# A decoder layer on one core: SiLU by table on ACT, decay exponents by two full-array products, fillers on TensorE at both ends

**Profiler page.** One profiled execution on the slowest core, in us unless ns is written; L12 is line 12 of the kernel. 1 busy time (PEld: TensorE's weight loads), 2 busy tenths in 40 slices (PEclk: granted clock), 3 DMA queues, 4 the chain that ended last, 5 costly groups with the idle time before them and its releaser, 6 DMA issues.

```text
span 892.2 us, 21288 instructions
## 1 busy us (share of the span) xinstructions
PE 803.7 (90%) x7928; PEld 589.3 (66%) x7928; DVE 779.4 (87%) x2286; ACT 695.7 (78%) x1372; POOL 194.9 (22%) x237
## 2 busy tenths in 40 slices
PE   3899999999999999999999999999999999966431
PEld 3667677777777677777777776777777777634221
DVE  4565679999999999999999999999999999897755
ACT  2786788888889898898888898988888888754432
POOL 6300013121220313131212202131313121223121
PEclk9899999999999999999999999999999999998555
DMA  6311110211020211110210202011111101000000
GB/s 188 74 18 25 25 37 14 49 33 17 26 48 26 46 28 37 38 37 14 57 16 30 44 25 47 27 38 36 37 25 47 17 28 34 21 18 12 0 12 24
DMA packets 51586, 30.64 MB, mean 34 GB/s; under 512 B 40442, under 2 KB 42444, under 8 KB 51484
## 3 DMA queue, kind: packets, MB, share of 16 engines
q1 hardware_dynamic: 51052, 28.17, 13.8%
q10 hardware_dynamic: 432, 1.11, 0.4%
HBM read 16.68 MB, written 4.19 MB: 23 GB/s over the span
## 4 chain that ended last, share of the span: by engine, by line
PE 51%; DVE 26%; ACT 10%; issue 6%; SPq 2%; POOL 1%; DMA 1%; ACTq 0%; POOLq 0%; DVEq 0%
PE pM L2384 6%; PE pP L2334 5%; PE pP L2336 4%; PE pP L2335 4%; DVE fa L1778 3%; DVE hm L1795 3%; PE pDec L2371 3%; DVE fa L1780 2%; PE pDec L2368 2%; DVE u L1786 2%; ACT L771 2%; DVE ML L1658 2%; DVE conv L1604 2%; PE pC L2507 2%; PE pC L2478 2%
## 5 line engine op out<-in xcount | busy, mean ns | idle before, releaser
L2334 PE MATMUL pP<-xn_hi,G_hi 128*128 128x256 f32 x512 | 157.9, 308 | 1.0 <-ACT P L746 1.0
L746 ACT ACTIVATE P<-pP 128x512 f32<-128x512 f32 x256 | 148.1, 598 | 11.6 <-PE pP L2336 10.5
L2335 PE MATMUL pP<-xn_lo,G_hi 128*128 128x256 f32 x512 | 144.0, 281 | 0.0
L2336 PE MATMUL pP<-xn_hi,G_lo 128*128 128x256 f32 x512 | 143.8, 281 | 0.0
L2384 PE MATMUL pM<-P,xnT 128*64 128x512 f32 x512 | 133.7, 597 | 0.3
L2334 PEld LDWEIGHTS pP<-xn_hi,G_hi 128*128 128x128 f32 x512 | 97.3, 190 | 18.0 <-issue 10.3
L2335 PEld LDWEIGHTS pP<-xn_lo,G_hi 128*128 128x128 f32 x512 | 97.7, 191 | 3.2 <-issue 0.7
L1658 DVE TENSOR_TENSOR ML<-pM,Lm 128x512 f32<-128x512 f32 x128 | 87.6, 684 | 14.0 <-PE pM L2384 11.6
L2336 PEld LDWEIGHTS pP<-xn_hi,G_lo 128*128 128x128 f32 x512 | 97.2, 190 | 0.0
L604 POOL TENSOR_TENSOR rs_c<-ve_c,half_pow 128x4 f32<-128x4 f32 x48 | 48.5, 1011 | 197.8 <-DVE nm_c L1750 100.9
L595 POOL TENSOR_TENSOR u<-u,fa 128x512 f32<-128x512 f32 x32 | 40.8, 1276 | 226.3 <-ACT u L846 226.3
(11 more groups left out here) (240 smaller groups left out, 2055.2 us busy)
## 6 DMA issues: line engine op xcount, KB each, us to landing
v_nat<-vT SPq DMA_DIRECT2D x256, 32.0 KB, 2.1
x_in<-in_x SPq DMA_DIRECT2D x16, 256.0 KB, 2.8
x_res<-in_x SPq DMA_DIRECT2D x16, 256.0 KB, 2.6
ctxT<-in_ctx_t SPq DMA_DIRECT2D x16, 256.0 KB, 3.0
out_x<-x SPq DMA_DIRECT2D x16, 256.0 KB, 2.0
P<-in_wc ACTq DMA_DIRECT2D x2, 512.0 KB, 6.6
P<-in_wb SPq DMA_DIRECT2D x2, 512.0 KB, 9.0
fa<-in_w_t SPq DMA_DIRECT2D x1, 256.0 KB
```

Source lines behind the costliest of these rows:

```text
L746: act.activation(P[:, half, 2 * pair:2 * pair + 2, 0:w], pP[k % 2][:, 0:2 * w].rearrange("p (h l) -> p h l", h=2), ACT.Copy).then_inc(p_co ...
L2334: pe.matmul(dst, w_hi, x_hi, start=True, stop=False)
L2335: pe.matmul(dst, w_hi, x_lo, start=False, stop=False)
L2336: return pe.matmul(dst, w_lo, x_hi, start=False, stop=True)
```

**Timings so far.**

- time, median of 3 runs: 896.4 us (895.97 to 896.45)
- the profiled execution: 894.32 us, its span 892.2 us
- PE busy: 803.7 us, 90% of the span
- DVE busy: 779.4 us, 87%
- ACT busy: 695.7 us, 78%
- POOL busy: 194.9 us, 22%
- mean granted TensorE clock: 0.953 of full speed

**Reference program.**

```python
x = layernorm(x + attn(x))            # a state-space block with 16 heads, and a memory
x = layernorm(x + xattn(x, ctx))      # cross attention on 64 context positions, with a mask
x = layernorm(x + ffn(x))             # quantised, 512 hidden channels, a conv of 3 taps, SiLU

# inside attn
xn   = rmsnorm(x) * norm_w
val, gate, B, C, dt = split(xn @ w_in.T)
val  = silu(causal_conv4(val) + conv_b)
ld   = softplus(dt + dt_bias) * -exp(A_log)
cum  = cumsum(ld)                                  # by head, along the positions
L    = where(l >= m, exp(cum[l] - cum[m]), 0)      # 64 x 64 for each head
Y    = ((C @ B.T) * L) @ val + D_skip * val
out  = (Y * silu(gate)) @ w_out.T
out  = out + 0.5 * memory_read(out) @ w_read.T     # a decayed, causal product of out with itself
return x + out

# inside ffn
h = silu(depthwise_conv3(act_quant(x) @ w1q.T) + conv_b)
return act_quant(h) @ w2q.T                        # one scale for each position, over 512 channels
```

**Patch.** What it does:

- **SiLU on ACT.** The three Tanh activations become Silu activations that write the result; the DVE steps on L1614, L1630 and L1786 and the POOL steps on L595 and L596 are gone, and the constants lose their factors. `conv` gets a buffer for each half and `fa` one for each of the four blocks; room comes from buffers that are now shared (`xs` is `x_in`, `x3` is `r3`, `sc` lies in `vv`, `hm` in `fa`).
- **Decay by two products.** The own term is one product of 512 columns with a bank `cum_diag`, in which block hh holds the rows of head hh alone; the blocks are put there by 16 small transfers a batch on SP (`move_cum`, eight for each half of the units). The other term is one product of the whole array, for which POOL writes `cum2`, the sums once for each half of the heads (`spread_cum`, two steps a batch).
- **Fillers.** `warm(bank, count)` issues products of a constant into a bank that nobody reads: 37 of them in the first batch, 110 in the tail, in eleven places.
- **Order.** The lists of all engines and of SP's queue are written anew.

```diff
-        xs = sb("xs", [128, T, 128])
+        xs = x_in
-        cum3 = [sb(f"cum3_{i}", [128, GS, L], BF16) for i in range(2)]
-        conv = sb("conv", [128, GS, L])
+        cum3 = sb("cum3", [CUM_ROWS, GS, L], BF16)
+        cum_diag = sb("cum_diag", [128, GS, HH, L], BF16)
+        conv = sb("conv", [128, JJ, GS, L])
-        own_head = sb("own_head", [128, HH, 128], BF16)
-        negR = sb("negR", [128, 2, HH * L], BF16)
+        cum2 = [sb(f"cum2_{i}", [128, GS, 2, L], BF16) for i in range(2)]
+        own_half = sb("own_half", [128, 128], BF16)
+        negR = sb("negR", [128, HH * L], BF16)
-        fa = sb("fa", [128, 2, GS, L])
+        fa = sb("fa", [128, FB, GS, L])
...
# SP
+            def move_cum(n, half):
+
+                sp.wait_ge(a_read.sem, a_read.at(n, A_CT))
+                if n == 0:
+                    sp.wait_ge(s_pool0, 12)
+                sp.wait_ge(dec_mm.sem, dec_mm.unit(FIRST_UNIT[n] + HALF * half - GS + HALF - 1))
+                mine = slice(HALF * half, HALF * half + HALF)
+                for hh in range(HH):
+                    sp.dma_start(cum_diag[hh:CUM_ROWS:HH, mine, hh, :], cum3[hh:CUM_ROWS:HH, mine, :])\
+                      .then_inc(cum_moved[half].sem, 16)
             def body(g):
-                load_x(g + 2)
-                load_c(g)
-                move_v(g + 1)
-                store(g - 3)
+                load_c(g - 1)
+                load_x(g + 1)
+                move_v(g)
+                move_cum(g, 0)
+                move_cum(g, 1)
+                store(g - 4)
# POOL
-            def ffn_silu(d, c):
-                pool.wait_ge(f_tanh.sem, f_tanh.at(d, c + 1))
-                silu(ch_u, d, u[:, c, 0:late_width(d)], flat(fa[:, c % 2, 0:late_seqs(d), :])).then_inc(u_most_ready.sem, 1)
+            def spread_cum(n):
+
+                pool.wait_ge(a_read.sem, a_read.at(n, A_CT))
+                pool.wait_ge(dec_mm.sem, dec_mm.at(n - 2, UNITS))
+                for h2 in range(2):
+                    last = pool.tensor_scalar(cum2[n % 2][0:CUM_ROWS, 0:seqs_in(n), h2, :], cum3[:, 0:seqs_in(n), :],
+                                              sel[:, HH + h2:HH + h2 + 1], None, ALU.mult)
+                last.then_inc(cum_spread.sem, 1)
# ACT
-                act.activation(vT[n % 2][:, jj, 0:width(n)], flat(conv[:, 0:seqs_in(n), :]), ACT.Tanh, scale=0.5)\
-                   .then_inc(val_tanh.sem, 1)
+                act.activation(vT[n % 2][:, jj, 0:width(n)], flat(conv[:, jj, 0:seqs_in(n), :]), ACT.Silu)\
+                   .then_inc(vT_ready.sem, 1)
-                act.activation(gT[n % 2][:, jj, 0:width(n)], pA[:, 0:width(n)], ACT.Tanh, scale=0.5).then_inc(gate_tanh.sem, 1)
+                act.activation(gT[n % 2][:, jj, 0:width(n)], pA[:, 0:width(n)], ACT.Silu).then_inc(a_read.sem, 1)
             def place_cum(n):
 
                 act.wait_ge(a_mm.sem, a_mm.at(n, A_CT))
-                act.wait_ge(dec_mm.sem, dec_mm.at(n - 2, UNITS))
-                if n == 0:
-                    act.wait_ge(s_pool0, POOL_SETUP)
-                act.activation(flat(cum3[n % 2][0:CUM_ROWS, 0:seqs_in(n), :]), pA[0:CUM_ROWS, 0:width(n) // 2].bitcast(BF16), ACT.Copy)\
+                act.wait_ge(cum_spread.sem, cum_spread.at(n - 1, 1))
+                for moved in cum_moved:
+                    act.wait_ge(moved.sem, moved.at(n - 1, 16 * HH))
+                act.activation(flat(cum3[:, 0:seqs_in(n), :]), pA[0:CUM_ROWS, 0:width(n) // 2].bitcast(BF16), ACT.Copy)\
                    .then_inc(a_read.sem, 1)
-                if c >= 2:
-                    act.wait_ge(u_most_ready.sem, u_most_ready.at(d, c - 1))
-                act.activation(fa[:, c % 2, 0:late_seqs(d), :], seqs(ffn_bank(d, c)[:, 0:late_width(d)]), ACT.Identity,
+                act.activation(fa[:, c, 0:late_seqs(d), :], seqs(ffn_bank(d, c)[:, 0:late_width(d)]), ACT.Identity,
-                act.activation(u[:, c, 0:late_width(d)], flat(fa[:, c % 2, 0:late_seqs(d), :]), ACT.Tanh, scale=0.5)\
-                   .then_inc(f_tanh.sem, 1)
+                act.activation(u[:, c, 0:late_width(d)], flat(fa[:, c, 0:late_seqs(d), :]), ACT.Silu)\
+                   .then_inc(u_ready.sem, 1)
# DVE
-            def value_silu(n, jj):
-                dve.wait_ge(val_tanh.sem, val_tanh.at(n, jj + 1))
-                v = vT[n % 2][:, jj, 0:width(n)]
-                dve.scalar_tensor_tensor(v, v, 1.0, flat(conv[:, 0:seqs_in(n), :]),
-                                         ALU.add, ALU.mult).then_inc(vT_ready.sem, 1)
-            def gate_silu(n, jj):
...
-            def ffn_silu(d, c):
...
-                dve.wait_ge(x3_ready.sem, x3_ready.at(d - 1, 1))
+                dve.wait_ge(stored.sem, stored.at(d - 1, 16))
# PE
+            def warm(bank_of, count):
+
+                for _ in range(count):
+                    pe.matmul(bank_of[:, :], warm_src[:, 0:1].broadcast_to([128, 128]),
+                              warm_src[:, 0:1].broadcast_to([128, 512]), start=True, stop=True)
             def decay(g, s):
...
                 if s == 0:
-                    pe.wait_ge(a_read.sem, a_read.at(g, A_CT))
+                    pe.wait_ge(cum_spread.sem, cum_spread.at(g, 1))
...
-                for hh in range(HH):
-                    pe.matmul(pDec[:, L * hh:L * hh + L], own_head[:, hh, :], cum3[g % 2][:, s, :],
-                              start=(hh == 0), stop=False)
-                for h2 in range(2):
-                    last = pe.matmul(pDec[64 * h2:64 * h2 + 64, :], cum3[g % 2][:, s, :], negR[:, h2, :],
-                                     start=False, stop=True)
-                last.then_inc(dec_mm.sem, per_unit(g))
+                if s % HALF == 0:
+                    pe.wait_ge(cum_moved[s // HALF].sem, cum_moved[s // HALF].at(g, 16 * HH))
+                pe.matmul(pDec[:, :], own_half[:, :], flat(cum_diag[:, s, :, :]), start=True, stop=False)
+                pe.matmul(pDec[:, :], flat(cum2[g % 2][:, s, :, :]), negR[:, :], start=False, stop=True)\
+                    .then_inc(dec_mm.sem, per_unit(g))
```

More of the change, by code:

```diff
@@ L345, in build @@
         p_copied = sig("p_copied", H)
+        cum_spread = sig("cum_spread", 1)
+        cum_moved = [sig(f"cum_moved{i}", 16 * HH) for i in range(2)]
         dec_mm = sig("dec_mm", UNITS)
@@ L1029, in fill @@
-                copy_x1T(0)
+                gate_silu(2, 0)
+                copy_queries(0)
+                gate_silu(2, 1)
+                decay_exp(1, 5)
+                attention_exp(0)
+                place_cum(2)
                 copy_p(2, 0, 3)
-                copy_queries(0)
-                gate_tanh_step(2, 0)
+                decay_exp(1, 6)
+                copy_weights(0)
                 copy_p(2, 0, 4)
+                place_v(2, 0)
+                decay_exp(1, 7)
                 copy_p(2, 0, 5)
-                rms_apply(3)
@@ L1069, in fill @@
+                copy_p(2, 1, 4)
+                conv_bias(3, 0)
+                decay_exp(2, 4)
+                copy_memory_values(1)
+                copy_p(2, 1, 5)
+                ffn_bias(0, 1)
+                ffn_silu(0, 0)
+                copy_p(2, 1, 6)
+                value_silu(3, 0)
+                ffn_silu(0, 1)
+                ffn_bias(0, 2)
+                hidden_abs(0, 0)
+                hidden_abs(0, 1)
                 conv_bias(3, 1)
-                copy_memory_values(1)
@@ L1206, in drain @@
-            def drain():
+            def drain():
+                third_apply(9)
+                softplus_parts(12)
+                decay_exp(11, 2)
+                softplus_log(12)
+                copy_p(11, 1, 2)
+                copy_out(10)
+                copy_p(11, 1, 3)
+                copy_xq_hi(9)
+                decay_exp(11, 3)
+                ffn_bias(9, 0)
+                conv_bias(12, 0)
+                copy_p(11, 1, 4)
+                decay_exp(11, 4)
+                copy_memory_values(10)
+                copy_p(11, 1, 5)
+                ffn_bias(9, 1)
+                copy_p(11, 1, 6)
+                ffn_silu(9, 0)
+                value_silu(12, 0)
+                ffn_silu(9, 1)
+                ffn_bias(9, 2)
@@ L1387, in drain @@
-                copy_p(14, 1, 6)
+                ffn_bias(12, 1)
+                ffn_silu(12, 0)
+                ffn_silu(12, 1)
+                copy_p(14, 1, 6)
+                hidden_abs(12, 0)
+                ffn_bias(12, 2)
+                value_silu(15, 0)
+                conv_bias(15, 1)
                 copy_p(14, 1, 7)
-                decay_exp(14, 4)
-                ffn_bias(12, 2)
+                ffn_silu(12, 2)
+                first_apply(13)
                 copy_p(15, 0, 0)
+                ffn_bias(12, 3)
@@ L1392, in drain @@
+                value_silu(15, 1)
+                copy_x1T(13)
                 copy_p(15, 0, 1)
[L1393 to L1404 removed]
@@ L1602, in conv_taps @@
                 for back in range(1, K_CONV):
-                    late = conv[:, 0:seqs_in(n), back:]
```

(18 more changed lines are left out.)

1932 lines of the change are left out of this document (910 added, 1022 removed).

**Forecast.** The prediction took DVE as the bound before and ACT after. From 894.3 us it subtracted 28.3 (steady stretch), 2 (fill) and 11.5 (tail), giving 852.5; 2.1 for the median made 854.6 us, own range 844 to 866, overall 836 to 884.

**Outcome.** Change in run time: -1.8%.

The changed kernel takes **879.1 us** (median of 4, 878.6 to 880.9) against 896.2 for the kernel before: 0.982 of its time, 95% interval 0.981 to 0.983. The forecast was 854.6. The profiled executions have spans of 876.8 and 892.2 us, so 15.4 us have to be found, where the forecast had 41.8.

What follows compares the result with a forecast made beforehand.

Steps and rivals of the forecast that it cites:

- Floors 45.57 (ACT), 45.35 (DVE): Steady stretch: the busy times per period taken as limits; with 1.1 us added for mutual waits, a period of 46.7 us.
- PE is the bound after all: Rival, steady stretch: PE sets the period, so only 0.7 us a period is won, 874 us; chance 0.08.
- VectorE as the bound before: Steady stretch of the kernel before: DVE, busy 47.33 us a period, is the bound, with ACT 6.2 us below.
- VectorE and ACT after: Steady stretch: DVE loses six steps of 0.60 us, to 45.35 us a period; ACT rises from 42.77 to 45.57.
- Table loads: Steady stretch, ACT: four a batch instead of two, 1283 ns each, about 1.40 us in cost, no drain behind.
- Decay step: Steady stretch, PE: two products take 0.48 us instead of 0.57, 0.7 us a batch less, counted as nothing.
- The new chain: Steady stretch: eight transfers before the first decay step take 6.9 us, hidden by 8.5 us of ACT work; cost nothing.
- decay transfers come late: Rival, steady stretch: transfers queued on SP behind move_v's second half, 3.2 us late every batch, 900 us; chance 0.07.
- Fill: To 184 us: 2 us less; fillers win at most 5.5, against a decay chain up to 6.9 longer and extra loads.
- Tail: From 800 us: 11.5 us less, from clock 6, POOL 1.3, taps 4.1, last norm 1.45, minus 1.3.
- The move of the last norm: Tail, DVE: last_norm(14) moves ahead of the taps, where DVE waits anyway, and wins 1.45 us.
- the fillers do harm: Rival, tail: 38 fillers ahead of ffn_down(14) delay the last batch's quantise some 8 us, 868.6 us; chance 0.10.

Runs made afterwards that it cites:

- own_products: The changed kernel with the old form of the decay's own part, eight small products per sequence and no transfers: 879.1 us.
- one_move: The changed kernel with one transfer per half of a batch instead of eight, the own part of seven of eight heads left out: 862.8 us.
- before_pe_light: The kernel before, without the third product of each head pair (correction by the low part of the weights): 886.9 us.
- tanh: The changed kernel with Tanh in the place of Silu in three places, so ScalarE loads no second table: 877.2 us.
- dve_place: The changed kernel with the sums copied earlier on ACT and the first half's blocks written by VectorE instead of eight transfers, all batches: 885.3 us.
- mixed: The changed kernel with the sums copied earlier on ACT and VectorE writing the first half's blocks for batches 0 to 3 only: 867.0 us.
- no_warm_fill: The changed kernel without the filler products in the fill: 880.5 us.

**Why the prediction was wrong, point by point.**

**The step that failed** is PE in the steady stretch. The prediction read 48.37 us of busy PE in a period of 48.95, said that 98.8% "does not prove PE full", and set the period from "Floors 45.57 (ACT), 45.35 (DVE)" alone; of PE's own saving it said "count it as nothing because ACT ends later". The order of the three was wrong: with VectorE light PE ends last, at 48.6 with the old decay products (own_products) and at 47.6 with the new ones (one_move). The evidence taken against PE, eight small products shown with 0.40 us that take 0.33, was too little: over eight steps it is 0.6 us a period, and 2.8 lay between PE's 48.37 and ACT's 45.57. The rival "PE is the bound after all" had the mechanism, at 0.08, with 0.7 a period and 874; the period measured was 0.65 less in the even part (48.95 to 48.3) and the time 879. That 0.65 lies so near 0.7 is luck: the new product alone gave 1.0, the lighter VectorE 0.35, and the transfers took 0.7 back.

**VectorE as the bound before**: half right. before_pe_light shows it at 48.6 with PE lightened, but PE's floor stands beside it. That is what made the whole saving on VectorE worth so little.

**VectorE and ACT after**: near in size. VectorE's busy time fell by 2.9 us a period (47.33 to 44.4) where 3.6 were forecast, ACT's rose by 2.25 where 2.8 were. **Table loads**: right, 1283 ns and the next activation 0.01 us behind; tanh puts the cost of the second pair in this kernel at two us or less. **Decay step**: near, 0.43 us against 0.48 taken, 1.1 us a batch less instead of 0.7.

**The new chain, "Cost nothing, with 1.6 us to spare"**: wrong by two terms. The chain itself was sized well, since two errors offset: from the first issue at 408.84 to the landing at 416.08 it is 7.2 us, against 6.9; the issues are longer than assumed (0.72 instead of 0.60), the landing shorter (1.79 instead of 2.1). But the cover was counted on ACT, up to the exponential that reads the product. The product itself stands in PE's queue; PE had done everything ahead of it 6.3 us after the first issue (415.17) and then stood still, with everything behind it. And place_cum came 3 us after the sums were ready, queued on ACT, which the forecast had not looked at. The wait costs 0.7 us a period (48.3 against one_move's 47.6). The rival "decay transfers come late" had 3.2 us a batch, on another ground (transfers of the values ahead on SP), which the chain does not show.

**Fill**: forecast 2 less, "against it, the first batch's decay chain is up to 6.9 us longer". That cost was real: with most of the transfers gone, or half of them taken by VectorE, the fill ends 6 to 8 us earlier (one_move, dve_place, mixed), so the new fill would have gained about 7 and gave it all back. Most of it is the first batch's: from its load to the next one it is 35.6 to 37.4 us in the kernels with all the transfers and 30.7 to 32.8 in the others; the next three intervals of one_move are 0.7 to 1.4 shorter than the changed kernel's. own_products, which has none of the transfers but PE's old products, ends its fill at 181.5; how the 7 divide was not measured. The fillers there, for which the prediction had up to 5.5 us, contribute nothing (no_warm_fill).

**Tail**: forecast 11.5 for its own parts and 3.6 for the shorter periods, measured 11.4 together. Of this the fillers are 4.5 (forecast 6 of clock, less their part of 1.3); the other 6.9 are the rest of the change, forecast at 6.85 before the loads' part was taken off. Two of its terms can be read from the traces. The eight taps of the last feed-forward run from 851.39 to 857.20, 5.8 us instead of 10.2: 4.4, forecast 4.1.

```profile
851.39 0.74 DVE L1774 SCALAR_TENSOR_TENSOR fa<-pD,fcw,fa 128x504 f32<-128x504 f32 x1 [1.06 <-ACT fa L854]
...
856.46 0.74 DVE L1776 SCALAR_TENSOR_TENSOR fa<-pP,fcw,fa 128x504 f32<-128x504 f32 x1
```

The move of the last norm was forecast at 1.45 and gave 0.25 at most. The hidden quantise, which it stood ahead of, follows DVE's scales by 1.45 us before (876.30 to 877.75) and still by 1.20 after (861.82 to 863.02), because it waits for PE to spread them. The rest, POOL's steps among it, was not measured by itself. What the tail lacks is about the shorter periods' 3.6.

The rival "the fillers do harm" did not come true with the 38, though a smaller block does cost something:

```profile
831.92 8.47 PE L2245 MATMUL pM<-warm_src 128*128 128x512 bf16 x38
841.68 1.07 PE L2520 MATMUL pD<-w,qi 128*128 128x128 bf16 x16 [1.28 <-DVE qi L1806]
...
847.34 2.35 PE L2245 MATMUL pM<-warm_src 128*128 128x512 bf16 x6
```

Behind the 38, PE still waits 1.28 us for the quantised values. The 16 ahead of the last down-projection end within 0.1 us of its operand (867.45 against 867.35). The six ahead of the last up-projection end at 849.69, 0.8 us after its operand is ready on DVE (848.86). On balance the fillers gain; whether shorter blocks would gain more was not tried.

**What to carry to other kernels.**

Here one engine was busy 97% and another 99% of a stretch; both had their floor within 0.4 us of the period, and a saving on one was worth only the way down to the other's. Where two engines look full, leave work out of each in turn before pricing the change and see which floor the period comes down to. Count the cover of a new transfer on the engine in whose queue its consumer stands in order, not on the one that finally needs the value, and look at how long the producer's own copy is queued. When an activation moves to a function that makes further table loads, write the order around it anew as well: with Silu in the place of Tanh the kernel was 13% slower in the old order, and in the new one the further loads cost some two us at most.

**What the runs showed of the hardware that was not expected.**

A transfer of 3 KB between two places of the on-chip memory takes SP longer to issue than one of 32 KB: 720 ns for a block of the sums (six partitions, four pieces of 64 bf16 each), against 600 for a piece of the values, which moves within that memory too:

```profile
L524 SPq DMA_DIRECT2D cum_diag<-cum x256: 720/721/1027, 38.7 to 759.8; - x128
```

Eight of them in a row are 6 us of issue, more than three times the landing of one; VectorE writes the same eight blocks in 8 operations of 0.27 us.
